# Self attention with six of 32 probability tiles of a block summed by accumulating transfers from GpSimd

## The edit

Of the 32 tiles of a block, tiles 1, 6, 11, 16, 21 and 26 are no longer added by VectorE. GpSimd issues a transfer for each: the first copies its ring slot into a tile M, the others accumulate their slot onto M, and each waits for the one before. VectorE adds the other 26 tiles into one sum S (25 additions instead of 27). M and S have two buffers each, which blocks take in turn. TensorE sums M and then S over the partitions, one in each of two steps, instead of five groups in three steps, and the value products are put off by two steps instead of three. The ring has 8 slots instead of 7; M and S together take 4 tiles where the groups took 5. ScalarE takes the slot of a moved tile again once its transfer has landed.

```diff
@@ -43,9 +43,10 @@
 GN_EPS, LN_EPS, PATCH_EPS = 1e-5, 1e-5, 1e-4
 SCALE0 = 10.0
 SCALE1 = float(P) ** -0.5
-PBUFS = 7
-GROUPS = (7, 7, 6, 6, 6)
-NGROUP = len(GROUPS)
+PBUFS = 8
+MOVED = (1, 6, 11, 16, 21, 26)
+ADDED = tuple(k for k in range(NT) if k not in MOVED)
+NMOVE, NADD = len(MOVED), len(ADDED) - 1
 QUAD = 4
 LOGIT_BOUND = 64.0
 EG = 4
...
@@ -1023,12 +1024,12 @@
     with ExitStack() as tmp:
         def sbt(name, shape, dt=f32):
             return tmp.enter_context(nc.sbuf_tensor(name, shape, dt))
-        S = sbt("S", [P, NGROUP, H * BANK])
+        S = sbt("S", [P, 2, H * BANK])
+        M = sbt("M", [P, 2, H * BANK])
         zc = sbt("zc", [P, H * BANK // P])
         HALF = BANK // 2
         T = NC * NT
-        STEP_OF_SUMS = (1, 1, 2, 2, 3)
-        FIRST_VALUES, CATCH_UP = 4, 8
+        FIRST_VALUES = 3
 
         def block(i):
             return slice(i * BANK, (i + 1) * BANK)
@@ -1045,22 +1046,15 @@
 
             return 1 + 3 * (t % 2)
 
-        def place(t):
-
-            kt, g = t % NT, 0
-            while kt >= GROUPS[g]:
-                kt -= GROUPS[g]
-                g += 1
-            return t // NT * NGROUP + g, kt
-
         def adds_through(t):
 
-            n, r = place(t)
-            before = n // NGROUP * (NT - NGROUP) + sum(GROUPS[k] - 1 for k in range(n % NGROUP))
-            return before + max(r, 1)
-
-        def adds_of_group(n):
-            return n // NGROUP * (NT - NGROUP) + sum(GROUPS[k] - 1 for k in range(n % NGROUP + 1))
+            i, kt = t // NT, t % NT
+            return i * NADD + max(ADDED.index(kt), 1)
+
+        def moves_through(t):
+
+            i, kt = t // NT, t % NT
+            return i * NMOVE + MOVED.index(kt) + 1
 
         with nc.Block() as block_:
             @block_.sync
@@ -1076,6 +1070,24 @@
                     for h in range(H):
                         sp.dma_start(inverse_of(i)[h * D:(h + 1) * D], zi_d[h:h + 1, :].broadcast_to([D, BANK])).then_inc(sem("inverse_in"), 16)
 
+            @block_.gpsimd
+            def _(pool):
+                for i in range(NC):
+                    for n, kt in enumerate(MOVED):
+                        t = i * NT + kt
+                        pool.wait_ge(sem("exp_done"), 2 * t + 2)
+                        if i or n:
+                            pool.wait_ge(sem("tile_moved"), 16 * (i * NMOVE + n))
+                        if n == 0:
+                            if i >= 2:
+                                pool.wait_ge(sem("block_summed"), i - 1)
+                            pool.dma_start(M[:, i % 2, :], PR[:, t % PBUFS, :]).then_inc(sem("tile_moved"), 16)
+                        else:
+                            pool.dma_start(M[:, i % 2, :], PR[:, t % PBUFS, :], accum_op=ALU.add).then_inc(sem("tile_moved"), 16)
+                pool.wait_ge(sem("tile_moved"), 16 * NMOVE * NC)
+                number = sem("tile_moved").num
+                nc.gpsimd.dma_reset(range(number, number + 1))
+
             @block_.tensor
             def _(pe):
                 def scores(t):
@@ -1101,16 +1113,21 @@
                                                 PR[:, t % PBUFS, h * BANK:(h + 1) * BANK], start=(kt == 0), stop=(kt == NT - 1))
                     last.then_inc(sem("pv_done"), 1)
 
-                def sums(n):
-
-                    i, g = n // NGROUP, n % NGROUP
-                    if g == 0:
-                        pe.wait_ge(sem("weighted_out"), i + 1)
-                    pe.wait_ge(sem("group_added"), adds_of_group(n))
+                def sum_moved(i):
+
+                    pe.wait_ge(sem("weighted_out"), i + 1)
+                    pe.wait_ge(sem("tile_moved"), 16 * NMOVE * (i + 1))
                     for h in range(H):
-                        last = nc.tensor.matmul(ps[h * D:(h + 1) * D, 7, :], ones[:, 0:D], S[:, g, h * BANK:(h + 1) * BANK],
-                                                start=(g == 0), stop=(g == NGROUP - 1))
-                    last.then_inc(sem("group_summed"), 1)
+                        nc.tensor.matmul(ps[h * D:(h + 1) * D, 7, :], ones[:, 0:D], M[:, i % 2, h * BANK:(h + 1) * BANK],
+                                         start=True, stop=False)
+
+                def sum_added(i):
+
+                    pe.wait_ge(sem("tile_added"), NADD * (i + 1))
+                    for h in range(H):
+                        last = nc.tensor.matmul(ps[h * D:(h + 1) * D, 7, :], ones[:, 0:D], S[:, i % 2, h * BANK:(h + 1) * BANK],
+                                                start=False, stop=True)
+                    last.then_inc(sem("block_summed"), 1)
 
                 def project(i):
 
@@ -1133,9 +1150,10 @@
                     if t + 1 < T:
                         scores(t + 1)
                     if i and 1 <= kt < FIRST_VALUES:
-                        for g in range(NGROUP):
-                            if STEP_OF_SUMS[g] == kt:
-                                sums((i - 1) * NGROUP + g)
+                        if kt == 1:
+                            sum_moved(i - 1)
+                        else:
+                            sum_added(i - 1)
                         continue
                     for k in range(1 if not i or kt == FIRST_VALUES else 2):
                         if due < t:
@@ -1144,8 +1162,8 @@
                 values(T - 1)
                 for i in range(NC - 1):
                     project(i)
-                for g in range(NGROUP):
-                    sums((NC - 1) * NGROUP + g)
+                sum_moved(NC - 1)
+                sum_added(NC - 1)
                 project_last()
 
             @block_.scalar
@@ -1155,7 +1173,7 @@
                     nc.scalar.activation(heads_of(i), ps[:, 7, :], ACT.Copy).then_inc(sem("weighted_out"), 1)
 
                 def take_sums(i):
-                    act.wait_ge(sem("group_summed"), (i + 1) * NGROUP)
+                    act.wait_ge(sem("block_summed"), i + 1)
                     nc.scalar.activation(inverse_of(i), ps[:, 7, :], ACT.Copy).then_inc(sem("sums_out"), 1)
 
                 for t in range(T):
@@ -1163,7 +1181,10 @@
                     if t >= PBUFS:
                         k = t - PBUFS
                         act.wait_ge(sem("pv_done"), k + 1)
-                        act.wait_ge(sem("group_added"), adds_through(k))
+                        if k % NT in MOVED:
+                            act.wait_ge(sem("tile_moved"), 16 * moves_through(k))
+                        else:
+                            act.wait_ge(sem("tile_added"), adds_through(k))
                     act.wait_ge(sem("scores_done"), t + 1)
                     nc.scalar.activation(PR[:, t % PBUFS, 0:BANK], ps[:, 0, :], ACT.Exp, scale=SCALE1).then_inc(sem("exp_done"), 1)
                     if i and kt == 1:
@@ -1177,19 +1198,21 @@
 
             @block_.vector
             def _(dve):
-                def add_to_group(t):
-                    n, r = place(t)
+                def add_tile(t):
+                    i, kt = t // NT, t % NT
+                    r = ADDED.index(kt)
                     if r == 0:
                         return
-                    dst = S[:, n % NGROUP, :]
+                    dst = S[:, i % 2, :]
                     dve.wait_ge(sem("exp_done"), 2 * t + 2)
                     if r == 1:
-                        if n >= NGROUP:
-                            dve.wait_ge(sem("group_summed"), n - NGROUP + 1)
-                        nc.vector.tensor_tensor(dst, PR[:, (t - 1) % PBUFS, :], PR[:, t % PBUFS, :], ALU.add).then_inc(sem("group_added"), 1)
+                        if i >= 2:
+                            dve.wait_ge(sem("block_summed"), i - 1)
+                        first = i * NT + ADDED[0]
+                        nc.vector.tensor_tensor(dst, PR[:, first % PBUFS, :], PR[:, t % PBUFS, :], ALU.add).then_inc(sem("tile_added"), 1)
                     else:
-                        dve.wait_ge(sem("group_added"), adds_through(t) - 1)
-                        nc.vector.tensor_tensor(dst, dst, PR[:, t % PBUFS, :], ALU.add).then_inc(sem("group_added"), 1)
+                        dve.wait_ge(sem("tile_added"), adds_through(t) - 1)
+                        nc.vector.tensor_tensor(dst, dst, PR[:, t % PBUFS, :], ALU.add).then_inc(sem("tile_added"), 1)
 
                 def invert(i):
                     dve.wait_ge(sem("sums_packed"), 16 * (i + 1))
@@ -1210,10 +1233,11 @@
                         invert(i - 1)
                     if i and kt == 20:
                         divide(i - 1)
-                    add_to_group(t)
+                    if kt in ADDED:
+                        add_tile(t)
                 for i in range(NC - 1):
                     add_out(i)
-                dve.wait_ge(sem("group_summed"), NC * NGROUP)
+                dve.wait_ge(sem("block_summed"), NC)
                 for part in range(2):
                     half = slice(part * HALF, (part + 1) * HALF)
                     over, above = inverse_of(NC - 1)[:, half], heads_of(NC - 1)[:, half]
```

(2 more changed lines are left out.)

## The computation

```python
qkv = (x @ W_qkv + b_qkv).reshape(b, n, H, D, 3)        # b 4, n 4096, H 4, D 32
q, k, v = ...
scores = jnp.einsum('bhnd,bhmd->bhnm', q, k) * scale
att = jax.nn.softmax(scores, axis=-1)
out = jnp.einsum('bhnm,bhmd->bhnd', att, v)
out = jnp.transpose(out, (0, 2, 1, 3)).reshape(b, n, e)
return out @ W_proj + b_proj
```

## The kernel as it stood

| | |
|---|---|
| time, median of 3 | 3594.07 us (3593.39 to 3597.12) |
| profiled execution's own time | 3591.54 us |
| its span | 3589.5 us |
| TensorE busy | 3166.2 us (88%) |
| VectorE busy | 2865.5 us (80%) |
| ScalarE busy | 2407.7 us (67%) |
| GpSimd busy | 141.0 us (4%) |
| mean DMA rate | 24 GB/s |

### Profiler output for the unedited kernel

How to read it: one execution, slowest core, us unless ns; L and a number is a source line. 1 busy time by engine, 2 the same in 40 slices (tenths; PEclk the granted TensorE clock), 3 DMA queues, 4 the chain that set the end, 5 groups by cost and what they waited for, 6 DMA issues and landing times. The chain is left out here.

```text
span 3589.5 us, 62236 instructions
## 1 busy us (share of the span) xinstructions
PE 3166.2 (88%) x26669; PEld 1446.6 (40%) x26669; DVE 2865.5 (80%) x2836; ACT 2407.7 (67%) x2786; POOL 141.0 (4%) x131
## 2 busy tenths in 40 slices
PE   5789999994978999997678999999597899999768
PEld 4643333333744333333554333333374433333345
DVE  5858999995757999998585899999575799999823
ACT  3229999983407999996322999998340799999610
POOL 1100000000100000000110000000010000000010
PEclk9899999996988999998789999999698999999969
DMA  0000000001000000000100000000100000000078
GB/s 28 0 0 2 8 5 5 8 5 60 1 0 1 5 5 8 5 5 27 37 0 0 2 8 5 5 8 5 60 1 0 1 5 5 8 5 5 27 259 341
DMA packets 33070, 86.21 MB, mean 24 GB/s; under 512 B 11824, under 2 KB 12240, under 8 KB 30336
## 3 DMA queue, kind: packets, MB, share of 16 engines
q1 hardware_dynamic: 27264, 56.77, 4.8%
q0 software_dynamic: 4352, 16.78, 1.3%
q10 hardware_dynamic: 1152, 8.39, 0.6%
HBM read 60.49 MB, written 21.43 MB: 23 GB/s over the span
## 5 line engine op out<-in xcount | busy, mean ns | idle before, releaser
L1192 DVE TENSOR_TENSOR S<-S,ring 128x2048 f32<-128x2048 f32 x704 | 1613.8, 2292 | 87.1 <-ACT ring L1174 17.2
L1174 ACT ACTIVATE ring<-ps 128x1536 f32<-128x1536 f32 x1024 | 1486.4, 1452 | 0.0
L1100 PE MATMUL ps<-ring,V 128*32 128x512 f32 x8192 | 1077.3, 606 | 1.1 <-ACT ring L1174 1.1
L1168 ACT ACTIVATE ring<-ps 128x512 f32<-128x512 f32 x1024 | 613.9, 600 | 102.2 <-PE ps L1089 99.2
L1089 PEld LDWEIGHTS ps<-qhi,khi 32*128 32x128 f32 x4096 | 196.9, 182 | 894.5 <-ACT ring L1168 785.4
L1089 PE MATMUL ps<-qhi,khi 32*128 32x512 f32 x4096 | 520.8, 498 | 33.1 <-ACT ring L1168 24.3
L1189 DVE TENSOR_TENSOR S<-ring 128x2048 f32<-128x2048 f32 x160 | 365.7, 2286 | 79.7 <-ACT ring L1174 79.5
L1089 PE MATMUL ps<-qlo,khi 32*128 32x512 f32 x4096 | 416.2, 393 | 0.0
L1089 PE MATMUL ps<-qhi,klo 32*128 32x512 f32 x4096 | 414.8, 393 | 0.0
L1100 PEld LDWEIGHTS ps<-ring,V 128*32 128x32 f32 x8192 | 170.4, 108 | 400.2 <-issue 372.4
L768 PE MATMUL ps<-C,XT 128*128 128x512 f32 x512 | 220.8, 593 | 5.8 <-DVE C L676 5.8
(11 more groups left out here) (247 smaller groups left out, 2616.6 us busy)
## 6 DMA issues: line engine op xcount, KB each, us to landing
W<-in_L_ffn_weight_dram POOLq DMA_DIRECT2D x16, 1024.0 KB, 9.9
W<-in_L_ffn_weight_dram SPq DMA_DIRECT2D x16, 1024.0 KB, 15.0
X<-in_x_dram SPq DMA_DIRECT2D x16, 512.0 KB, 5.9
t_scratch<-X SPq DMA_DIRECT2D x4, 2048.0 KB, 7.0
inverse_over_qlo<-zi_scratch SPq DMA_DIRECT2D x112, 64.0 KB, 2.1
tin<-t_scratch SPq DMA_DIRECT2D x3, 2048.0 KB, 13.2
out_dram<-tin ACTq DMA_DIRECT2D x6, 1024.0 KB, 3.9
sel_scratch<-rest SPq DMA_DIRECT2D x4, 1024.0 KB, 6.8
```

Of the source, the lines that this page charges most:

```text
L1100: last = nc.tensor.matmul(ps[h * D:(h + 1) * D, 7, :], V[:, kt, h * D:(h + 1) * D], PR[:, t % PBUFS, h * BANK:(h + 1) * BANK], start=(kt = ...
L1168: nc.scalar.activation(PR[:, t % PBUFS, 0:BANK], ps[:, 0, :], ACT.Exp, scale=SCALE1).then_inc(sem("exp_done"), 1)
L1174: nc.scalar.activation(PR[:, t % PBUFS, BANK:H * BANK], ps[:, s:s + 3, :].rearrange("p a n -> p (a n)"), ACT.Exp, scale=SCALE1).then_inc(s ...
L1192: nc.vector.tensor_tensor(dst, dst, PR[:, t % PBUFS, :], ALU.add).then_inc(sem("group_added"), 1)
```

## Expected

The prediction took TensorE to bound the attention stage, two engines close behind. Savings of 48 us in the blocks and 10 us at image ends gave 3594 - 58 = 3536 us; it forecast 3538 us, range 3524 to 3578.

## On the chip

Faster: a run takes 1.8% less time than it did.

The changed kernel takes 3529.46 us (median of 4 runs, 3526.65 to 3532.21) against 3594.81 us for the kernel before in the same comparison: ratio 0.9818, 95% interval 0.9801 to 0.9835. The profiled execution took 3532.21 us, its span is 3530.5 us. That time was forecast at 3538 us with a range of 3524 to 3578.

What follows compares the result with a forecast made beforehand.

Steps and rivals of the forecast that it cites:

- double steps: Attention steps in which TensorE has two sets of sums or of value products; the second set was said to cost 0.86 us.
- TensorE sets the pace: In the attention stage TensorE bounds the time, busy 65.08 of a middle block's 65.73 us, two engines close behind.
- Two double steps go, 2 x 0.86 = 1.72 us a block, 48 us: One exposed step of sums and one of three catch-up steps go, in seven blocks of each of four images.
- the first double step of sums: First of a block's two steps for five sets of sums, taken as hidden behind ScalarE's copy of the weighted values.
- VectorE falls to 59.5 us, so it can't take over: In a block, VectorE goes from 27 additions, 64 us, to 25, 59.5 us, and so does not become the bound.
- Three sets fewer at each image's end, 10 us: Before each image's last division three sets of sums go, 3 x 0.86 = 2.6 us, 10 us in all.
- A transfer takes 7 to 10 us, which fits: Each 1 MB transfer lands within the 10.7 us available to each of six a block and leaves ring slots free in time.
- The slower side: Transfers take 12 us, six in a row make a block 72 us, ending near 3,795 us; chance of slower 0.18.

## Afterwards

### Why the prediction was right, and what its sum left out

**The outcome and its main cause.** The kernel became 65 us faster, 3594.8 to 3529.5, because TensorE, which paces the attention, has three sets of products fewer a block (a set sums one tile over its partitions) and with them two double steps fewer, in which ScalarE had to wait for it. With five sets and the three-step delay of the value products put back into the changed kernel, and the transfers and VectorE's relief kept, it took 3591.75 us, ratio 1.0001. The gain needed VectorE's relief as well: with two sets and the two-step delay in the kernel before, VectorE still at 27 additions and no transfers (three of the five group sums are left out of the divisor), the time was 3554.6 us, 38 of the 65 us, and with two of those additions cut to 8 of 2048 columns it was 3526.9 us. So TensorE's two sets bring 38 us by themselves, VectorE's relief nothing by itself, and on top of the two sets another 25 to 28 us; in the traces 21 us of these stand in the attention's blocks and ends.

**"TensorE sets the pace": right.** In a middle block it was busy 65.08 of 65.73 us, and all of ScalarE's 3.85 us of idle time in it ended with TensorE's products. It was the step that decided, since the average of the whole kernel showed VectorE at 80% and its additions as the costliest group. The lead is thin, though: an ordinary step took 1.90 us, and where TensorE had one set and waited for ScalarE it took 1.81 us (468.73 to 470.54 in the changed kernel), so there the two stood within 0.09 us of each other.

**"Two double steps go, 2 x 0.86 = 1.72 us a block, 48 us": right, a little small.** A block fell from 65.73 to 63.86 us. Both stalls went, worth 1.63 us in ScalarE's idle time. The rest was left out of the count: where the first double step of sums went, which was called hidden behind ScalarE's copy, the step became 0.08 us shorter, and the wait ahead of the copy of the sums also fell by 0.08. From the first to the last copy of the weighted values, seven blocks in each image, the traces give 458.7 to 445.4 us, 13.3 us an image and 53 us in all.

**"VectorE falls to 59.5 us, so it can't take over": right, and more important than the prediction made it.** It treated VectorE's relief as a condition that is met, and gave it no part of the sum. With 27 additions VectorE held a block at 64.4 us. The prediction's own figures, 64 us for 27 additions and 64 us for the new block, already stood side by side, and said that without the transfers not all of the gain could come.

**"Three sets fewer at each image's end, 10 us": the size was somewhat off.** From the last copy of the weighted values to the start of the last addition to X the four images went from 64.4 to 56.4 us together, 8.0 us. The sets left, but the rest of that path (reciprocal, division, projection) stayed. Here too fewer sets alone were not enough: with two sets and VectorE at 27 additions the four ends took 62.6 us, only 1.8 us less, and with VectorE relieved but five sets they took 64.7 us.

**Not in the sum:** the first block of an image, which has no sums before it, was 3.0 us shorter over the four images. That is TensorE's granted clock in the two traces and not the change. Before, these blocks took 65.97, 66.73, 66.72 and 66.01 us at a mean clock of 0.95, 0.93, 0.93 and 0.95, and after it 63.30, 65.84, 66.69 and 66.52 us at 1.00, 0.95, 0.93 and 0.93; at the same clock the two kernels agree to about 0.2 us. The stages outside the attention were 5.2 us longer in the changed kernel's trace, 3.0 of it in the experts' stage after the last image; that is no cost of the transfers either, since the kernel with two sets and no transfers took the same 220.1 us from the last image on, and the seven traces give 1424.1 to 1430.0 us for these stages. 53.2 + 8.0 + 3.0 - 5.2 = 59.0 us is the difference of the two spans. The attention's own gain is 53.2 + 8.0 = 61.2 us; what the medians, which differ by 65 us, have beyond it was not isolated, and the runs of one kernel spread over 4 to 13 us. The forecast of 3538 us stood 2 us above its own sum of 3536, without a term for it, and both lie above the measured 3529.5.

**"A transfer takes 7 to 10 us, which fits": right.** The accumulating ones landed 6.9 to 9.2 us after their issue, median 7.2, where 10.6 us are to be had for each on average (63.86 / 6) and the closest start five steps of 1.9 us, 9.5 us, apart. GpSimd's waits ahead of them all ended with ScalarE's exponentials, never with the transfer before. With five of the six left out the kernel took 3528.7 us, the same. The slower side, 12 us a transfer and 3,795 us, didn't come about: an accumulating transfer took 7.2 - 4.6 = 2.6 us more than a plain one of the same size. By the Trainium skill, the page "DMA: Bandwidth & Descriptors", the section on the anatomy of one DMA by GpSimd, a transfer takes 2.0 us plus its bytes at 436 GB/s; for 1 MB that is an estimate of 4.4 us, and the plain transfers' median of 4.6 us agrees.

### What to carry to other kernels

Where three engines stand within a few per cent of each other, find the one whose step is the pace, and then write down the floor of each of the others beside the new target: the gain of the first is cut off at the highest of them. Work that only accumulates could be given to the DMA engines here because the reader of the result had a slack of several tiles. Before that is done, compare a transfer's landing time with both the distance between two transfers in a chain and the time after which the source buffer is wanted again.

### What the runs showed of the hardware

An accumulating transfer of 1 MB from SBUF to SBUF, 128 x 2048 float32, landed in 7.2 us (median of 160, at least 6.9), a plain one in 4.6 us, so with the addition it took 1.6 times as long; GpSimd was busy 0.85 us and 0.55 us with the issue. At a DMA share of 0.48 VectorE's two-input additions kept their 2292 ns and TensorE its 62.55 us a block: with five of six transfers gone the same numbers stood there, 2292 ns and 62.56 us. The page "SBUF — State Buffer" of the Trainium skill, in the section on who interferes with whom, says that DMA doesn't contend with a compute engine, and that an instruction of VectorE with two SBUF inputs contends with GpSimd only where that reads SBUF; by that rule, the trace agrees.
